# Mean aggregation with per-group norm and stores, sums taken in the projection, and one load for the weights of all layers

## The edit

- `aggregate` no longer joins `c.ODD` into `c.ACC` when it is called with `merge=False`; `project_add` then adds the two buffers tile by tile where it scaled by the degree before, and the scaling moves behind the product (`with_own`).
- The clearing of `c.ODD` moves to ScalarE in every call with `clear=True`, ahead of its staging of indices.
- VectorE adds up the first 24 tiles in `project_add` (`add_up`), so that the norm needs two matmuls for the mean.
- The norm works by five groups of CH = 5 tiles, its ReLU is on ScalarE, and each finished group is stored to the table at once by SyncE.
- The weights of all three layers are loaded in one block ahead of the first layer.

```diff
-def aggregate(c, table, key, weighted=False, clear=True, own=None):
+def aggregate(c, table, key, weighted=False, clear=True, own=None, merge=True):
...
             def _(act):
                 def stage(k, h, first):
                     stage_index(c, act, key, idx_ring, k, h, None if first else s["product"])
+
+                if clear:
+                    nc.scalar.activation(c.ODD[:, :], c.zeros[:, 0:1].broadcast_to([P, G * AW]), ACT.Copy).then_inc(s["cleared"].sem, 1)
...
-                nc.vector.memset(c.ODD[:, :], 0.0).then_inc(s["vec"].sem, 1)
+                nc.vector.memset((c.ACC if clear else c.ODD)[:, :], 0.0).then_inc(s["vec"].sem, 1)
+                v.wait_ge(s["vec"].sem, s["vec"].at(1))
                 if clear:
-                    nc.vector.memset(c.ACC[:, :], 0.0).then_inc(s["vec"].sem, 1)
-                v.wait_ge(s["vec"].sem, s["vec"].at(1 + clear))
+                    v.wait_ge(s["cleared"].sem, s["cleared"].at(1))
...
-                nc.vector.tensor_tensor(even, even, odd, ALU.add).then_inc(s["vec"].sem, 1)
+                if merge:
+                    nc.vector.tensor_tensor(even, even, odd, ALU.add).then_inc(s["vec"].sem, 1)
...
-def project_add(c, weigh, w, add, before=None):
+def project_add(c, weigh, w, add, before=None, beside=None):
...
                     add(g, c.bank[4 + g % 2][:, 0:D]).then_inc(s["outcome_used"].sem, 1)
+                    if beside is not None:
+                        beside(v, g)
...
-def batchnorm_relu(c, gamma, beta, eps=1e-5):
+def batchnorm_relu(c, sums, gamma, beta, table=None, eps=1e-5):
...
+    parts = G // CH
...
-                token_sums(c, pe, c.ACC, AW, c.bank[0][:, 0:D]).then_inc(s["product"].sem, 1)
...
-                with pe.Fori(0, (G - 1) // 2) as i:
-                    for b in range(2):
-                        add(i * 2 + b, b)
...
+                nc.tensor.matmul(c.bank[0][:, 0:D], c.ones[:, :], sums[:, :], start=True, stop=False)
+                nc.tensor.matmul(c.bank[0][:, 0:D], c.ones_last[:, :], c.ACC[:, (G - 1) * AW:(G - 1) * AW + D], start=False, stop=True)\
+                    .then_inc(s["product"].sem, 1)
+                for g in range(G):
+                    if g % CH == 0:
+                        pe.wait_ge(s["turned_out"].sem, s["turned_out"].at(g // CH + 1))
+                    last = nc.tensor.matmul(c.bank[1][:, 0:D], (c.ones if g < G - 1 else c.ones_last)[:, :], q3[:, g, :],
+                                            start=(g == 0), stop=(g == G - 1))
...
-                per_tile(act, square, lambda g, b: None)
+                for i in range(parts):
+                    act.wait_ge(s["rows_ready"].sem, s["rows_ready"].at(i + 1))
+                    nc.scalar.activation(part(q3, i), part(h3, i), ACT.Square).then_inc(s["turned_out"].sem, 1)
...
+                for i in range(parts):
+                    act.wait_ge(s["outcome"].sem, s["outcome"].at(i + 1))
+                    nc.scalar.activation(part(t3, i), part(t3, i), ACT.Relu).then_inc(s["outcome_used"].sem, 1)
...
-                with v.Fori(0, G) as g:
-                    h = c.rows(c.ACC, g, D, AW)
-                    nc.vector.tensor_tensor(h, h, mean[:, :], ALU.subtract).then_inc(s["rows_ready"].sem, 1)
+                for i in range(parts):
+                    nc.vector.tensor_tensor(part(h3, i), part(h3, i), wide(mean[:, :]), ALU.subtract).then_inc(s["rows_ready"].sem, 1)
...
-                ch.link(nc.vector.tensor_tensor(t3, h3, wide(scale[:, :]), ALU.mult))
-                ch.link(nc.vector.tensor_tensor(t3, t3, wide(beta), ALU.add))
-                ch.link(nc.vector.tensor_scalar(t3, t3, 0.0, None, ALU.max))
+                def scaled(i):
+                    if i < parts:
+                        nc.vector.tensor_tensor(part(t3, i), part(h3, i), wide(scale[:, :]), ALU.mult).then_inc(s["hidden"].sem, 1)
+                scaled(0)
+                for i in range(parts):
+                    scaled(i + 1)
+                    v.wait_ge(s["hidden"].sem, s["hidden"].at(i + 1))
+                    nc.vector.tensor_tensor(part(t3, i), part(t3, i), wide(beta), ALU.add).then_inc(s["outcome"].sem, 1)
+
+            if table is not None:
+                @block.sync
+                def _(sp):
+                    for i in range(parts):
+                        sp.wait_ge(s["outcome_used"].sem, s["outcome_used"].at(i + 1))
+                        sp.dma_start(table[i * TOK:(i + 1) * TOK, :].rearrange("(g p) d -> p g d", p=P), part(t3, i))\
+                            .then_inc(s["stored"].sem, 16)
+                    sp.wait_ge(s["stored"].sem, s["stored"].at(16 * parts))
...
+        load(c, [(table.rearrange("(g p) d -> p g d", p=P), c.T[:, :].rearrange("p (g d) -> p g d", d=D))] + [
+            pair for n in range(3) for pair in (
+                (as_k(wl[n][:, :]), weight_view(a["L3_gnn_Wl"][n, :, :])), (as_k(wr[n][:, :]), weight_view(a["L3_gnn_Wr"][n, :, :])),
+                (bl[n][:, :], a["L3_gnn_bl"][n:n + 1, :]), (gamma[n][:, :], spread(a["L3_gnn_gamma"][n, :])),
+                (beta[n][:, :], spread(a["L3_gnn_beta"][n, :])))])
         for layer in range(3):
...
-            aggregate(c, table, "dst", own=(wr, bl[:, :]))
...
+            aggregate(c, table, "dst", own=(wr[layer], bl[layer][:, :]), merge=False)
+
+            def both_rows(g, out):
+                at = slice(g * AW, g * AW + D)
+                return nc.vector.tensor_tensor(out, c.ACC[:, at], c.ODD[:, at], ALU.add)
 
             def with_own(g, product):
...
+                return nc.vector.scalar_tensor_tensor(c.ACC[:, g * AW:g * AW + D], product, c.rdeg[:, g:g + 1],
+                                                      c.T[:, g * D:(g + 1) * D], ALU.mult, ALU.add)
+
+            def add_up(v, g):
+                if 1 <= g < G:
+                    v.wait_ge(s["outcome_used"].sem, s["outcome_used"].at(g))
+                    if g == 1:
+                        nc.vector.tensor_copy(sums[:, :], c.ACC[:, 0:D]).then_inc(s["vec"].sem, 1)
+                    else:
+                        v.wait_ge(s["vec"].sem, s["vec"].at(g - 1))
+                        nc.vector.tensor_tensor(sums[:, :], sums[:, :], c.ACC[:, (g - 1) * AW:(g - 1) * AW + D], ALU.add)\
+                            .then_inc(s["vec"].sem, 1)
+            project_add(c, both_rows, wl[layer], with_own, beside=add_up)
+            s["vec"].passed(G - 1)
+            batchnorm_relu(c, sums, gamma[layer][:, :], beta[layer][:, :], table if layer < 2 else None)
```

More of the change, by code:

```diff
@@ L954, in aggregate @@
         s[n].passed(TILES)
-    s["vec"].passed(2 + clear)
+    s["vec"].passed(merge + 1)
+    if clear:
+        s["cleared"].passed(1)
     if own:
@@ L2630, in project_add, with part, wide @@
         s[n].passed(G)
-def batchnorm_relu(c, gamma, beta, eps=1e-5):
+def batchnorm_relu(c, sums, gamma, beta, table=None, eps=1e-5):
     nc, s = c.nc, c.s
+    parts = G // CH
+    t3 = c.T[:, :].rearrange("p (g d) -> p g d", d=D)
+    h3 = c.ACC[:, :].rearrange("p (g a) -> p g a", a=AW)[:, :, 0:D]
+    def part(buf, i):
+        return buf[:, i * CH:(i + 1) * CH, :]
+    def wide(x):
+        return x.unsqueeze(1).broadcast_to([P, CH, D])
     with ExitStack() as ctx:
@@ L2638, in batchnorm_relu @@
         mean, scale = sb("bn_mean", [P, D], FP32), sb("bn_scale", [P, D], FP32)
-        squares = sb("bn_squares", [P, 2 * D], FP32)
+        squares = sb("bn_squares", [P, G * D], FP32)
+        q3 = squares[:, :].rearrange("p (g d) -> p g d", d=D)
         with nc.Block() as block:
@@ L2651, in _ @@
-                with pe.Fori(0, (G - 1) // 2) as i:
-                    for b in range(2):
-                        add(i * 2 + b, b)
-                pe.wait_ge(s["turned_out"].sem, s["turned_out"].at(G))
-                nc.tensor.matmul(o, c.ones_last[:, :], squares[:, 0:D], start=False, stop=True).then_inc(s["product"].sem, 1)
+                nc.tensor.matmul(c.bank[0][:, 0:D], c.ones[:, :], sums[:, :], start=True, stop=False)
+                nc.tensor.matmul(c.bank[0][:, 0:D], c.ones_last[:, :], c.ACC[:, (G - 1) * AW:(G - 1) * AW + D], start=False, stop=True)\
+                    .then_inc(s["product"].sem, 1)
@@ L2657, in _ @@
+                for g in range(G):
[3 more added lines that the diff above has]
+                                            start=(g == 0), stop=(g == G - 1))
+                last.then_inc(s["product"].sem, 1)
             @block.scalar
             def _(act):
[L2659 to L2664, removed]
@@ L2682, in _ @@
                 ch.link(nc.vector.tensor_tensor(scale[:, :], scale[:, :], gamma, ALU.mult))
[L2683 to L2687, removed]
-                ch.link(nc.vector.tensor_tensor(t3, h3, wide(scale[:, :]), ALU.mult))
-                ch.link(nc.vector.tensor_tensor(t3, t3, wide(beta), ALU.add))
-                ch.link(nc.vector.tensor_scalar(t3, t3, 0.0, None, ALU.max))
+                def scaled(i):
[14 more added lines that the diff above has]
```

(23 more changed lines are left out.)

## The program it belongs to

```python
def _L3_gnn_ref(x, Wl, bl, Wr, gamma, beta, edge_index):
    src, dst = edge_index[0], edge_index[1]
    n = x.shape[0]
    deg = jax.ops.segment_sum(jnp.ones((src.shape[0],), dtype=x.dtype), dst, num_segments=n)
    deg = jnp.maximum(deg, 1.0)[:, None]
    for i in range(Wl.shape[0]):          # 3 layers
        agg = jax.ops.segment_sum(x[src], dst, num_segments=n) / deg
        h = agg @ Wl[i] + bl[i] + x @ Wr[i]
        mu = jnp.mean(h, axis=0)
        var = jnp.mean(jnp.square(h - mu), axis=0)
        h = (h - mu) * jax.lax.rsqrt(var + BN_EPS) * gamma[i] + beta[i]
        x = jax.nn.relu(h)
    return x
```

## Baseline

| what | value |
|---|---|
| median of 3 runs | 8571.36 us (8548.83 to 8573.58) |
| profiled execution, its own time | 8545.85 us |
| profiled execution, span | 8544.1 us |
| TensorE (PE) busy | 5992.5 us, 70% |
| VectorE (DVE) busy | 3966.5 us, 46% |
| ScalarE (ACT) busy | 1286.7 us, 15% |
| GpSimd (POOL) busy | 4509.9 us, 53% |
| mean granted clock of TensorE | 0.764 of full speed |

### One profiled run, no edit

How to read it: one execution, slowest core, us unless ns; L and a number is a source line. 1 busy time by engine, 2 the same in 40 slices (tenths; PEclk the granted TensorE clock), 3 DMA queues, 4 the chain that set the end, 5 groups by cost and what they waited for, 6 DMA issues and landing times. The chain is left out here.

```text
span 8544.1 us, 114189 instructions
## 1 busy us (share of the span) xinstructions
PE 5992.5 (70%) x20290; PEld 3702.7 (43%) x20291; DVE 3966.5 (46%) x11102; ACT 1286.7 (15%) x3711; POOL 4509.9 (53%) x4694
## 2 busy tenths in 40 slices
PE   4723887878845826664558767867677677677798
PEld 4722333333324714433447653336344344344576
DVE  6572445454451045667761015554444445445333
ACT  2201000000001211220012220002101001001333
POOL 1774776767727524766746116740674674673000
PEclk9999656555557968876777886559777777777899
DMA  0001334343335722332321433320332332332000
GB/s 29 2 2 53 104 105 105 105 104 104 104 79 186 239 60 87 104 85 83 104 70 29 146 116 104 104 70 0 112 105 58 113 105 57 115 105 55 14 15 22
DMA packets 427361, 718.08 MB, mean 84 GB/s; under 512 B 131403, under 2 KB 277918, under 8 KB 427230
## 3 DMA queue, kind: packets, MB, share of 16 engines
q0 software_dynamic: 211936, 512.30, 22.0%
q1 hardware_dynamic: 215294, 204.22, 7.7%
HBM read 643.62 MB, written 72.57 MB: 84 GB/s over the span
## 5 line engine op out<-in xcount | busy, mean ns | idle before, releaser
L882 PE MATMUL bank<-ag_rows,ag_hot 128*128 128x256 f32 x5824 | 2830.4, 600 | 898.6 <-DVE ag_hot L929 310.7
L882 PEld LDWEIGHTS bank<-ag_rows,ag_hot 128*128 128x128 f32 x5824 | 1274.6, 267 | 2414.2 <-issue 1054.3
L806 POOL DMA_INDIRECT ag_rows<-sage_table,ag_idx x1248 | 1183.9, 949 | 947.6 <-ACT ag_idx L791 583.4
L806 POOL DMA_INDIRECT ag_rows<-gcn_table,ag_idx x1248 | 1186.2, 951 | 524.9 <-issue 369.9
L939 DVE TENSOR_TENSOR ACC<-ACC,bank 128x256 f32 x1456 | 608.9, 418 | 1432.9 <-PE bank L882 1244.9
L939 DVE TENSOR_TENSOR ODD<-ODD,bank 128x256 f32 x1456 | 607.4, 417 | 442.3 <-PE bank L882 439.5
L200 POOL DMA_INDIRECT rec_dram_dst<-out_rec,slot x391 | 424.9, 1087 | 279.8 <-DVE slot L405 160.9
L806 POOL DMA_INDIRECT es_rows<-k_table,es_idx x416 | 394.5, 948 | 336.3 <-ACT es_idx L791 216.6
L929 DVE TENSOR_SCALAR ag_hot<-iota,rec_dst 128x128 f32<-128x128 f32 x2496 | 527.9, 300 | 37.0 <-issue 36.5
L806 POOL DMA_INDIRECT at_rows<-v_table,at_idx x416 | 394.8, 949 | 199.5 <-issue 120.0
L806 POOL DMA_INDIRECT ag_rows<-w_table,ag_idx x416 | 394.9, 949 | 192.4 <-issue 124.6
(11 more groups left out here) (433 smaller groups left out, 7817.8 us busy)
## 6 DMA issues: line engine op xcount, KB each, us to landing
rt_w<-in_L_ffn_w SPq DMA_DIRECT2D x132, 512.0 KB
rt_w<-in_L_ffn_Wd SPq DMA_DIRECT2D x36, 1024.0 KB
ag_rows<-gcn_table,ag_idx POOLq DMA_INDIRECT x1248
ag_rows<-sage_table,ag_idx POOLq DMA_INDIRECT x1248
rt_x<-L_sent SPq DMA_DIRECT2D x102, 128.0 KB
L_returned<-rt_out SPq DMA_DIRECT2D x102, 128.0 KB
sage_table<-T SPq DMA_DIRECT2D x3, 3200.0 KB
L_sent<-zeros SPq DMA_DIRECT2D x1, 8448.0 KB
```

What stands on the lines that cost most here:

```text
L806: nc.gpsimd.indirect_dma_start(rows[:, j * stride:j * stride + D], None, table[:, :], bass.IndirectOffsetOnAxis(ap=idx_ring[:, j:j + 1], a ...
L882: nc.tensor.matmul(c.bank[j % banks][:, 0:D], hot[:, q * P:(q + 1) * P], rows[:, q * D:(q + 1) * D], start=True, stop=True).then_inc(s["pr ...
```

## On the chip

Run time stayed within half a per cent, down by 0.41%.

The changed kernel took 8533.67 us (median of 5 runs, 8533.38 to 8535.44) beside 8573.58 us of the kernel before (8548.83 to 8575.42): a ratio of 0.9959, 95% interval 0.9945 to 0.9974, 40 us less. Run a second time beside the kernel before, both on one chip, it took 8517.89 us beside 8565.38 us: 0.9944, interval 0.9927 to 0.9961, 47 us less. The two intervals overlap. Both say faster by some 0.4 to 0.6%.

A forecast was written before the change was run, and what follows sets the result against it. GpSimd's 416 gathers bound each aggregation at 520 us, so only the serial work between layers could gain. Terms of -20, -31, -13, -22, -2, +23, +6 and +5 sum to -54 us: 8517 us, 8 times in 10 between 8490 and 8548.

The forecast's parts named there:

- The join: Between an aggregation's last sum and the projection: the join goes, 6.8 us a layer, -20 us for three layers.
- The sums of the tiles: After the projection: VectorE's 13.3 us wait becomes about 3 with two matmuls and the change of block, -31 us for three.
- The projection: In the projection: a third VectorE operation per tile, mostly under TensorE, +6 us.
- The squares: From the mean to the scale: 19.6 us falls to about 15, behind a fill of one group, -13 us.
- Norm and store by groups: From the scale to the next gather: 33.1 us falls to some 22, -22 us for two boundaries, -2 at the last layer.
- The clearing on ScalarE: Ahead of the first gather's indices: clearing ODD takes an estimated 5.7 us, in three layers and the weighted aggregation, +23 us.
- The weights of all layers in one load: Ahead of the first layer: loading the weights of two more layers, +5 us.
- The way to a slower kernel: VectorE limits the projection (+12 us a layer) and the squares' matmuls run at half clock (+10 a layer): about 8580 us.

## Review

### Why the prediction was right, and which terms were off

The forecast was 54 us less, 8517 us, in a range of 8490 to 8548; measured were 40 us less (8533.67 us) and, in a second comparison on one chip, 47 us less (8517.89 us). That this second time falls on the forecast one is luck, since the kernel before took 8565.38 us beside it. The main cause of the gain is as forecast: an aggregation is paced by GpSimd's gathers at 1.25 us each, 520 us a layer before and after, and the change shortens the serial work between the last gather of a layer and the first of the next. The steps there became 51.9 us shorter in the three layers (the traces of both kernels, without the gathers and the tail behind them), and the weighted aggregation lost 5.7 us to the new clearing: some 46 us less.

- **The join.** Forecast -20 us; the step from the last sum to the projection fell from 21.6 to 1.6 us. This was right, but it has a price that stood under another term: with the join put back and a plain copy in the projection, the three layers grew by only 12.6 us, mostly because adding two buffers tile by tile costs VectorE 418 ns where the copy takes 287.
- **The sums of the tiles.** Forecast -31 us; VectorE's wait for them fell from 13.3 to 1.5 us, -34.6 us with the change of block. With the sums put back on TensorE the layers grew by only 17.2 us, for the next two reasons.
- **The projection: the first mis-sized step.** The third operation of VectorE was to lie "mostly under TensorE", +6 us. It cost 12.8 us: 34.5 instead of 30.3 us a layer. Before, TensorE gave a product every 1.08 us, and VectorE waited 0.5 us for each; now VectorE is busy for 18.2 of 20 us with three operations a tile (418, 484 and 416 ns), waits half as long, and a tile takes 1.27 us. The groups of the operation that takes the product, before and after, with their idle time in us last (75 tiles):

```profile
L2723 DVE TENSOR_TENSOR ACC<-bank,T 128x256 f32<-128x256 f32 x75 | 31.8, 425 | 39.1 <-PE bank L2618 39.1
L2747 DVE SCALAR_TENSOR_TENSOR ACC<-bank,rdeg,T 128x256 f32<-128x256 f32 x75 | 36.3, 484 | 19.3 <-PE bank L2626 17.7
```

Without the third operation the projection took 31.3 us, so about 3.3 us of the 4.3 a layer are its own. The operations that got longer (418 and 484 ns, where 345 and 425 stood) have a part in it: with the first one at 287 ns and the third in place, the projection took 32.9 us. The longer second one was not tried by itself.
- **The squares: the second.** Forecast -13 us; measured -5.8. The forecast took the time of matmuls that ran behind a busy TensorE. Now TensorE runs only some 1 us of matmuls for the mean and then has nothing to do for 3.35 us before the first group of squares, and the granted clock is 0.50, which is 1.2 GHz, in the first 5 us of the squares, and 1.00 before and mostly after. With eight idle matmuls put into that gap the clock stayed at 2.4 GHz and the step fell from 17.2 to 14.4 us, 2.8 us a layer; that is the 15 us of the forecast. What ran before the gap counts as well: with the sums of the tiles put back on TensorE, 12.0 us of matmuls stood ahead of a gap of the same length, and the clock stayed at 1.00 in two layers of three. The Trainium skill, page "TensorE: Matmul & The Clock Gate", section "What's actually happening", says it in one line: "the default state is throttled, and activity releases the throttle"; the rows here agree, 0.50 behind the mean's few matmuls and the gap, 1.00 with the gap filled.
- **Norm and store by groups.** Forecast -24 us without the clearing. Passes and boundary together became 15.7 us shorter although two clearings of 5.6 us stand in them now: -27 us, a little better. The forecast's 33.1 us "from the scale to the next gather" are the time from the norm's first pass, which begins 3.2 us behind the scale. Those 3.2 us did not change, so the difference is not touched by this. Against the 33.1 us stand 15.4 us of passes and 5.2 us of boundary without the clearing: 20.6 us, where some 22 were forecast. With the table stored in one piece behind the norm, the boundary grew from 10.9 to 18.15 us, so 7.3 us a boundary come from storing beside the norm and some 3.3 from the weights having left it. Working by groups costs VectorE next to nothing: five subtractions of 1280 columns take 7.10 us, one pass over all 6400 took 6.83. The Trainium skill, page "VectorE: DVE Perf Modes", section "The TRN2 errata — SBUF-src ops pay a fixed extra latency per instruction", gives (N+151)/0.96 ns for an fp32 add of N columns, an estimate of 1491 ns for 1280; the trace has 1485 for the subtraction.
- **The clearing on ScalarE.** Forecast +23 us in four aggregations; with the clearing put back on VectorE, each first gather came 5.6 to 5.7 us earlier, 22.6 us in all, and no gather waited for VectorE's later start. The price was right, and it is the largest single loss within the change: VectorE had time to clear under the first 16 gathers, ScalarE had not.
- **The weights of all layers in one load.** Forecast +5 us; the first layer's load with its block became 5.7 us longer (11.4 us less the clearing).

The two mis-sized steps took 7 us each, 14 in all; the sums and the norm came out some 3 us each better than forecast, and so the steps end at 46 us and not at 40. That far the closeness of the sum is luck. The way to a slower kernel that the forecast named (a projection limited by VectorE, 12 us a layer, and squares at half the clock, 10 us a layer) did come about in part, with 4.3 and 2.8 us a layer. The remaining difference between 40 and 47 us lies within the intervals of the comparisons and is not explained by the change.

### What to carry to other kernels

Where one engine's queue paces a stage (here the gathers), price a change only by what stands between the last entry of one stage and the first of the next, and look at what the engine that feeds the first entry is given to do ahead of it: 5.7 us of clearing on the idle ScalarE cost as much as any other serial 5.7 us, while the same on the busier VectorE was free. Before work moves from TensorE to VectorE, add up VectorE's operations per tile against TensorE's pace, and ask whether TensorE falls idle in front of its next burst: here, with little work and 3.35 us of idle time ahead of it, that burst started at half the clock in most layers.

### What the runs showed of the hardware that was not expected

- The pace of the indirect gathers on GpSimd differs between executions with the same instructions: the median pitch was 1.250 to 1.254 us, and a layer's 416 gathers took 520.1 us in one trace and 522.4 us in another. So a trace's gathers are to be compared before anything else is read from a difference of 0.2%.
- An idle time of 3.35 us on TensorE left the granted clock at 1.00 in two layers of three when 12.0 us of matmuls without a pause came before it, and at 0.50 in all three layers of the changed kernel's first trace, where some 1 us of matmuls behind another idle time of 1.2 us came before it.
- ScalarE's copy of a broadcast zero over 6600 columns took 5.70 us and VectorE's memset of the same buffer 5.56 us: the clearing costs much the same on either engine, and only its place decides.
